# A recommender tower on one core: TensorE's order between the two Gram halves of a turn

## The chip, the cores and the metric

The kernel runs on one core of a Trainium2 chip. The metric is the time of one execution on the device, in microseconds (us). Engines are called TensorE (PE in the profile; PEld is its weight load), VectorE (DVE), ScalarE (ACT), GpSimd (POOL) and SyncE (SP, which only issues transfers; SPq and ACTq are the queues on which SP and ScalarE issue theirs).

## The reference

For each of 2048 samples there are 27 vectors of 128 numbers: the dense features and one row from each of 26 embedding tables. All pairwise dot products of the 27 vectors (351 of them) go with the dense features into a network of three layers.

```python
e = jnp.stack([tbl_0[ids[:, 0]], ..., tbl_25[ids[:, 25]]], axis=1)
combined = jnp.concatenate([dense[:, None, :], e], axis=1)      # 2048 x 27 x 128
interactions = jnp.einsum('bfd,bgd->bfg', combined, combined)
flat = interactions[:, iu0, iu1]                                # upper triangle
h = jnp.concatenate([dense, flat, dense], axis=1)               # 607 columns
h = jnp.maximum(h @ W_top1 + b_top1, 0.0)                       # 512
h = jnp.maximum(h @ W_top2 + b_top2, 0.0)                       # 256
y = h @ W_top3                                                  # 1
```

All is float32. Both biases are nonzero.

## The kernel before

The batch is cut into 8 turns (0 to 7) of 256 samples; a turn has two halves, b = 0 and b = 1, of 128 samples. There is no scheduler: each engine has its instructions written out in order, and semaphores tie the engines together. TensorE, VectorE and ScalarE run the middle turns in a loop, with the network of turn t - 1 inside turn t.

Vectors reach the chip in two ways. Ten tables of 1000 rows are kept on the chip and read by matmuls with one-hot columns ("lookups"): SP loads the ids (`load_ids`, L180), ScalarE spreads them into PSUM (`spread_ids`, L500), VectorE compares them with row numbers (`make_onehot`, L420, one instruction on 128x2048 elements), TensorE multiplies (`look_up`, L274, 16 matmuls), ScalarE copies the result into `vecT` (`move_lookup`, L522). The other 16 tables are gathered by GpSimd with one indirect transfer each for a half (L267); GpSimd waits until the transposes of the turn before have freed the rows (L266). TensorE transposes the gathered rows in packs of four (`transpose`, L289), and a pack is moved to `vecT` by ScalarE, except packs 1 and 3 of the second half, which VectorE moves (`V_PACKS`, L140). The packs of the second half use two PSUM banks in alternation (`pack_bank`, L150), so the transposes of pack 2 wait until pack 0 has been moved, those of pack 3 until pack 1 has (L294).

`gram(b)` (L313) makes the Gram matrices of a half: 256 matmuls of 27 columns into `psG`. ScalarE copies one half of `psG` out and VectorE the other (`gram`, L539 and L437, four copies each). Then SP sends the result in nine transfers to `terms` (`spread`, L194), after which ScalarE and VectorE split it into a high and a low part (`high_terms`, `low_terms`) for layer 1. In the last turn SP sends only five of the second half's nine, and ScalarE the other four, at the end of its turn (L639 to L642).

The network for 256 samples: `layer1(m, c)` (L322) is one of four chunks of 128 outputs, 12 matmuls; ScalarE adds the bias and rectifies (`relu1`, L553). `layer2(m, c, chunks)` (L342) makes one of two chunks from the four rectified ones and may be given some of them at a time; `relu2` (L558); `layer3` (L351) makes y, which ScalarE copies and stores (`store_y`, L563). Layer 1 chunks and layer 2 chunks alternate between two banks, `psM`.

TensorE's order in a turn (L380 to L396): lookups 0 to 6, first half's packs 0 and 1, lookup 7, packs 2 and 3, lookups 8 and 9; layer 1 chunk 0 of the older turn; first Gram; layer 1 chunks 1 to 3; second half's packs 0 and 1; the first half of layer 2 chunk 0; packs 2 and 3; the rest of layer 2; second Gram; layer 3. Behind the loop come layers 1, 2 and 3 of the last turn, with nothing between them.

VectorE's order in a turn (L478 to L490), which the change leaves alone: one-hots 3 to 8, `low_terms` of both halves, one-hot 9, the next turn's one-hots 0 to 2, its share of the first Gram, packs 1 and 3 of the second half, its share of the second Gram. SP's order (L224 to L240): ids, dense features (behind `low_terms`), three more ids loads, the spread of the first half, an ids load, the spread of the second half. ScalarE's order is in the listing (L607 to L642).

Of the kernel before, what the change touches and what calls it, by code (L numbers as in the profile page):

```python
# [42 lines left out]
CHUNKS1, CHUNKS2 = HIDDEN1 // P, HIDDEN2 // P  # L43
# [8 lines left out]
def build(nc, dense_t, gather_ids, lookup_ids, gather_tables, lookup_tables, w_terms, b1, w2, b2, w3, out):  # L52
# [4 lines left out]
    with ExitStack() as ctx:  # L57
# [83 lines left out]
        S_PACKS = [[k for k in range(PACKS) if k not in V_PACKS[b]] for b in range(2)]  # L141
# [131 lines left out]
        def _(pe):  # L273
# [39 lines left out]
            def gram(b):  # L313
                for h in range(2):
                    for g in range(GROUP):
                        for q in range(QUADS):
                            at = b * P + ROWS * q + GROUP * h + g
                            last = pe.matmul(psG[ROWS * q:ROWS * q + VECTORS, h, g * VECTORS:(g + 1) * VECTORS],  # L318
                                             vecT[:, at, :], vecT[:, at, :], start=True, stop=True)
                    last.then_inc(gram_ready, 1)  # L320

            def layer1(m, c):  # L322
                if c == 0:
                    pe.wait_ge(high_ready, m * 2 + 2)

                    pe.wait_ge(mlp_moved, m * STEPS)
                    pe.wait_ge(item_low, ITEMS)
                    pe.wait_ge(constants_in, 16 * 4)
                elif c >= 2:
                    pe.wait_ge(mlp_moved, m * STEPS + c - 1)  # L330
                w = slice(c * P, (c + 1) * P)
                o = psM[c % 2][:, 0:SPAN]
                for j in range(TERMS):
                    pe.matmul(o, w1_high[:, j, w], terms_high[:, :, j, :], start=j == 0, stop=False)  # L334
                    pe.matmul(o, w1_low[:, j, w], terms_high[:, :, j, :], start=False, stop=False)  # L335
                if c == 0:
                    pe.wait_ge(low_ready, m * 2 + 2)
                for j in range(TERMS):
                    last = pe.matmul(o, w1_high[:, j, w], terms_low[:, :, j, :], start=False, stop=j == TERMS - 1)  # L339
                last.then_inc(mlp_ready, 1)  # L340

            def layer2(m, c, chunks):  # L342

                pe.wait_ge(mlp_moved, m * STEPS + max(chunks[-1] + 1, CHUNKS1 - 1 + c))
                for k in chunks:
                    last = pe.matmul(psM[c % 2][:, 0:SPAN], w2s[:, k, c * P:(c + 1) * P], h1[:, k, :],  # L346
                                     start=k == 0, stop=k == CHUNKS1 - 1)
                if chunks[-1] == CHUNKS1 - 1:
                    last.then_inc(mlp_ready, 1)

            def layer3(m):  # L351
                for k in range(CHUNKS2):
                    pe.wait_ge(mlp_moved, m * STEPS + CHUNKS1 + k + 1)
                    last = pe.matmul(psM[0][0:1, 0:SPAN], w3s[:, k:k + 1], h2[:, k, :],  # L354
                                     start=k == 0, stop=k == CHUNKS2 - 1)
                last.then_inc(mlp_ready, 1)
# [3 lines left out]
            def lookups_and_packs(turn, first=False):  # L360
                for u in range(MID):
                    look_up(turn, u, first)
                transpose(turn, 0, 0, first)
                transpose(turn, 0, 1, first)
                look_up(turn, MID, first)
                for k in range(2, PACKS):
                    transpose(turn, 0, k)
                for u in range(MID + 1, LOOKUPS):
                    look_up(turn, u, first)
# [6 lines left out]
            gram_ready_to_go(0, 1)  # L376
            gram(1)

            FIRST, SECOND = range(CHUNKS1 // 2), range(CHUNKS1 // 2, CHUNKS1)
            with pe.Fori(1, TURNS) as turn:  # L380
                lookups_and_packs(turn)
                layer1(turn - 1, 0)
                gram_ready_to_go(turn, 0)
                gram(0)
                for c in range(1, CHUNKS1):
                    layer1(turn - 1, c)
                transpose(turn, 1, 0)
                transpose(turn, 1, 1)
                layer2(turn - 1, 0, FIRST)
                for k in range(2, PACKS):  # L390
                    transpose(turn, 1, k)
                layer2(turn - 1, 0, SECOND)
                layer2(turn - 1, 1, range(CHUNKS1))
                gram_ready_to_go(turn, 1)
                gram(1)
                layer3(turn - 1)  # L396

            last_turn = TURNS - 1
# [14 lines left out]
        def pack_places(b, k):  # L413
            n = pack_slots(k)
            return (vecT[:, b * P:(b + 1) * P, 1 + k * PACK:1 + k * PACK + n],
                    pack_bank(b, k)[:, 0:n * P].rearrange("d (s p) -> d p s", s=n))
# [82 lines left out]
        def _(act):  # L499
            def spread_ids(turn, q, first=False):  # L500

                if q >= 2:
                    act.wait_ge(onehot_ready, turn * LOOKUPS + 2 * (q - 1))
                elif not first:
                    act.wait_ge(onehot_ready, turn * LOOKUPS - 2 * ((COUPLES - 1 - q) % 2))
                n = min(2, LOOKUPS - 2 * q)
                act.wait_ge(ids_in[q % 2], turn * (16 * BANK_LOADS[q % 2]) + 16 * (q // 2 + 1))
                n = min(2, LOOKUPS - 2 * q)
                act.activation(psI[q % 2][:, 0:n, :], ids[q % 2][:, 0:n, :], ACT.Copy).then_inc(ids_spread[q % 2], 1)  # L509
# [25 lines left out]
            def pack(turn, b, k):  # L535
                act.wait_ge(pack_ready, turn * (2 * PACKS) + b * PACKS + k + 1)
                act.activation(*pack_places(b, k), ACT.Copy).then_inc(scalar_packs, 1)  # L537

            def gram(turn, b, first=False):  # L539
                if not first:  # L540

                    act.wait_ge(spread_in[b], turn * SPREAD)
                for h in range(2):
                    act.wait_ge(gram_ready, turn * 4 + 2 * b + h + 1)
                    for q in (0, 1):
                        last = move_gram(lambda to, of: act.activation(to, of, ACT.Copy), b, h, q)  # L546
                last.then_inc(scalar_gram, 1)
# [5 lines left out]
            def relu1(m, c):  # L553
                act.wait_ge(mlp_ready, m * STEPS + c + 1)
                act.activation(h1[:, c, :], psM[c % 2][:, 0:SPAN], ACT.Relu, bias=b1s[:, c:c + 1])\  # L555
                   .then_inc(mlp_moved, 1)

            def relu2(m, c):  # L558
                act.wait_ge(mlp_ready, m * STEPS + CHUNKS1 + c + 1)
                act.activation(h2[:, c, :], psM[c % 2][:, 0:SPAN], ACT.Relu, bias=b2s[:, c:c + 1])\  # L560
                   .then_inc(mlp_moved, 1)
# [45 lines left out]
            def one_turn(turn, more):  # L607
                for u in range(MID):
                    move_lookup(turn, u)
                    if u % 2 == 0 and 3 <= u // 2 + 2 < COUPLES:  # L610
                        spread_ids(turn, u // 2 + 2)
                high_terms(turn - 1, 0)
                high_terms(turn - 1, 1)
                pack(turn, 0, 0)
                pack(turn, 0, 1)
                move_lookup(turn, MID)
                if more:
                    spread_ids(turn + 1, 1)
                for k in range(2, PACKS):
                    pack(turn, 0, k)  # L620
                for u in range(MID + 1, LOOKUPS):
                    move_lookup(turn, u)
                    if u == MID + 1:
                        move_dense(turn)
                        if more:
                            spread_ids(turn + 1, 0)
                relu1(turn - 1, 0)
                gram(turn, 0)
                for c in range(1, CHUNKS1):
                    relu1(turn - 1, c)  # L630
                for k in S_PACKS[1]:
                    pack(turn, 1, k)
                if more:
                    spread_ids(turn + 1, 2)
                relu2(turn - 1, 0)
                relu2(turn - 1, 1)
                gram(turn, 1)
                store_y(turn - 1)
                if not more:  # L639
                    act.wait_ge(vector_gram, turn * 2 + 2)  # L640
                    for t in range(SP_TRIPLES, TRIPLES):
                        spread_triple(act, 1, t)  # L642

            with act.Fori(1, TURNS - 1) as turn:
                one_turn(turn, True)
# [62 lines left out]
```

## Time and profile before

| | us |
|---|---|
| median of 3 runs | 385.1 |
| lowest and highest run | 384.9, 387.53 |
| the profiled execution's own time | 385.19 |
| its span, first to last instruction | 383.4 |

Busy in the span: TensorE 337.1 us (88%), VectorE 251.8 (66%), GpSimd 252.1 (66%), ScalarE 187.9 (49%). A row of the timeline says: start, length, engine, line, operation, what it writes and reads, how many instructions were merged, and in brackets how long the engine was idle before and what ended this. Times in rows count from the start of the span. A matmul's record ends at a modelled time, so records of matmuls in a row overlap; their spacing is told by the starts. PEclk is the clock granted to TensorE as a share of 2.4 GHz.

### The profile page before, as it was taken

How to read it: one execution, taken by the hardware profiler on the slowest of the kernel's cores; microseconds unless marked ns; L12 is line 12 of the kernel's file. 1: busy time of each engine (PE TensorE's matmuls, PEld its weight loads, DVE VectorE, ACT ScalarE, POOL GpSimd, SP SyncE). 2: the span in 40 equal slices, each digit the busy share in tenths (PEclk: the TensorE clock that was granted, in tenths of full speed). 3: DMA queues.
4: the chain of work that ended last, by engine and by line, in shares of the span. 5: the costliest groups of instructions: out<-in, count | busy, mean ns of one | idle time of the engine just before them, and what ended most of it. 6: DMA issues, size and time to landing. Idle time of an engine off the chain costs nothing.

```text
span 383.4 us, 14123 instructions
## 1 busy us (share of the span) xinstructions
PE 337.1 (88%) x6176; PEld 312.0 (81%) x6176; DVE 251.8 (66%) x191; ACT 187.9 (49%) x327; POOL 252.1 (66%) x263
## 2 busy tenths in 40 slices
PE   0758758798999998999989999999999999999667
PEld 0758647798979987898979997998889997999465
DVE  2989773997439792797539792897379763963310
ACT  2466433366344743466434743475345643465322
POOL 2878877777777777777777777777777777700000
PEclk9969988899899999999999999999999999999959
DMA  6982533225233423234233433334233523210000
GB/s 245 396 243 70 166 126 104 74 81 151 62 97 101 112 89 84 80 90 144 64 90 99 117 82 103 83 93 122 68 96 90 147 58 94 75 27 9 21 13 0
DMA packets 22819, 38.96 MB, mean 102 GB/s; under 512 B 6920, under 2 KB 11664, under 8 KB 22800
## 3 DMA queue, kind: packets, MB, share of 16 engines
q1 hardware_dynamic: 14316, 21.24, 17.3%
q0 software_dynamic: 8192, 16.79, 16.6%
q10 hardware_dynamic: 292, 0.67, 0.5%
q8 instruction: 12, 0.20, 0.2%
q14 instruction: 7, 0.06, 0.0%
HBM read 35.52 MB, written 0.01 MB: 93 GB/s over the span
## 4 chain that ended last, share of the span: by engine, by line
PE 79%; issue 6%; DVE 5%; DMA 4%; ACT 2%; SPq 2%; ACTq 1%
PE psT L285 18%; PE psT L286 17%; PE psG L318 15%; PE psM L346 7%; PE psM L334 5%; PE psM L335 4%; PE psM L339 4%; DMA ids<-lookup_ids 4%; PE psT L299 4%; PE psG L299 3%; DVE onehot L428 3%; PE psM L354 2%; DVE table_low L453 1%; SPq L169 1%; ACT gsb L546 1%
## 5 line engine op out<-in xcount | busy, mean ns | idle before, releaser
L267 POOL DMA_INDIRECT rows<-tbl,idx x256 | 251.3, 982 | 83.9 <-issue 76.5
L428 DVE TENSOR_TENSOR onehot<-psI,row_number 128x2048 fp32r<-128x2048 f32 x80 | 178.6, 2282 | 36.2 <-ACT psI L509 22.1
L285 PE MATMUL psT<-onehot,table_high 128*128 128x256 f32 x640 | 162.7, 293 | 20.8 <-DVE table_low L453 12.3
L286 PE MATMUL psT<-onehot,table_low 128*128 128x256 f32 x640 | 159.7, 289 | 0.0
L285 PEld LDWEIGHTS psT<-onehot,table_high 128*128 128x128 f32 x640 | 126.7, 198 | 24.8 <-issue 18.1
L286 PEld LDWEIGHTS psT<-onehot,table_low 128*128 128x128 f32 x640 | 126.9, 198 | 0.0
L527 ACT ACTIVATE vecT<-psT 128x256 f32<-128x256 f32 x80 | 55.6, 698 | 67.3 <-PE psT L286 64.9
L318 PE MATMUL psG<-vecT 128*27 128x27 f32 x4096 | 59.3, 195 | 15.8 <-issue 8.4
L409 DVE COPY gsb<-psG 27x432 f32<-27x432 f32 x64 | 38.8, 606 | 51.0 <-PE psG L318 45.5
L318 PEld LDWEIGHTS psG<-vecT 128*27 128x27 f32 x4096 | 48.3, 105 | 28.8 <-issue 25.4
L546 ACT ACTIVATE gsb<-psG 27x432 f32<-27x432 f32 x64 | 33.3, 521 | 54.7 <-PE psG L318 49.4
L334 PE MATMUL psM<-terms_high,w_high 128*128 128x256 f32 x128 | 35.5, 306 | 6.8 <-ACT terms_high L551 6.8
L335 PE MATMUL psM<-terms_high,w_low 128*128 128x256 f32 x128 | 34.3, 297 | 0.0
L509 ACT ACTIVATE psI<-ids 128x512 f32<-128x512 int32 x40 | 27.3, 683 | 11.8 <-DMA ids<-lookup_ids 11.7
L334 PEld LDWEIGHTS psM<-terms_high,w_high 128*128 128x128 f32 x128 | 26.6, 208 | 7.6 <-ACT terms_high L551 7.3
L346 PE MATMUL psM<-h,w2s 128*128 128x256 f32 x128 | 30.2, 380 | 0.7 <-ACT h L555 0.7
L555 ACT ACTIVATE h<-psM,b1s 128x256 f32<-128x256 f32 x32 | 15.2, 474 | 27.5 <-PE psM L339 27.4
L335 PEld LDWEIGHTS psM<-terms_high,w_low 128*128 128x128 f32 x128 | 26.5, 207 | 0.0
L346 PEld LDWEIGHTS psM<-h,w2s 128*128 128x128 f32 x128 | 23.1, 190 | 3.4 <-ACT h L555 0.8
L435 DVE COPY vecT<-psT 128x512 f32<-128x512 f32 x16 | 11.1, 692 | 21.2 <-PE psT L299 21.2
L339 PE MATMUL psM<-terms_low,w_high 128*128 128x256 f32 x128 | 21.8, 295 | 0.0
L537 ACT ACTIVATE vecT<-psG 128x512 f32<-128x512 f32 x32 | 19.8, 692 | 0.0
(28 smaller groups left out, 171.1 us busy)
## 6 DMA issues: line engine op xcount, KB each, us to landing
ids<-lookup_ids SPq DMA_DIRECT2D x40, 256.0 KB, 3.9
rows<-tbl,idx POOLq DMA_INDIRECT x256
stage<-tbl SPq DMA_DIRECT2D x7, 512.0 KB, 11.0
stage<-w_terms SPq DMA_DIRECT2D x5, 256.0 KB, 2.7
gsb<-tbl SPq DMA_DIRECT2D x2, 512.0 KB, 7.5
terms<-dense_t SPq DMA_DIRECT2D x8, 128.0 KB, 2.5
terms<-gsb SPq DMA_DIRECT2D x15, 39.0 KB
terms<-gsb SPq DMA_DIRECT2D x15, 36.0 KB
```

The source lines that it names most:

```text
L267: pool.indirect_dma_start(out=rows[b][:, s, :], out_offset=None, in_=table, in_offset=bass.IndirectOffsetOnAxis(ap=idx[:, 2 * turn + b, s: ...
L285: pe.matmul(o, table_high[u][:, k, :], hot, start=k == 0, stop=False)
L286: last = pe.matmul(o, table_low[u][:, k, :], hot, start=False, stop=k == BLOCKS - 1)
L318: last = pe.matmul(psG[ROWS * q:ROWS * q + VECTORS, h, g * VECTORS:(g + 1) * VECTORS], vecT[:, at, :], vecT[:, at, :], start=True, stop=True)
L334: pe.matmul(o, w1_high[:, j, w], terms_high[:, :, j, :], start=j == 0, stop=False)
L335: pe.matmul(o, w1_low[:, j, w], terms_high[:, :, j, :], start=False, stop=False)
L339: last = pe.matmul(o, w1_high[:, j, w], terms_low[:, :, j, :], start=False, stop=j == TERMS - 1)
L346: last = pe.matmul(psM[c % 2][:, 0:SPAN], w2s[:, k, c * P:(c + 1) * P], h1[:, k, :], start=k == 0, stop=k == CHUNKS1 - 1)
L409: return move(gsb[ROWS * b:ROWS * b + VECTORS, :, at:at + GROUP], psG[ROWS * q:ROWS * q + VECTORS, h, 0:GROUP * VECTORS] .rearrange("f (g ...
L428: dve.tensor_tensor(onehot[u % HOTS][:, :, :], psI[n][:, u % 2, :].unsqueeze(1).to_broadcast([P, BLOCKS, SPAN]), row_number[:, :].unsqueez ...
L527: act.activation(vecT[:, :, 1 + GATHERS + u], psT[u % 2][:, 0:SPAN], ACT.Copy)\
L546: last = move_gram(lambda to, of: act.activation(to, of, ACT.Copy), b, h, q)
```

## The change

Within a turn TensorE takes the second half's packs and Gram matrices earlier, with layer 1 chunks 1 and 2 between the packs; layer 1 chunk 3, all of layer 2 and layer 3 follow the second Gram. Layer 2 is no longer split. ScalarE's order is changed to match: it moves pack 0, rectifies chunk 1, moves pack 2, rectifies chunk 2, copies the second Gram, rectifies chunk 3 and both chunks of layer 2. VectorE, SP and GpSimd keep their order.

```diff
-            FIRST, SECOND = range(CHUNKS1 // 2), range(CHUNKS1 // 2, CHUNKS1)
             with pe.Fori(1, TURNS) as turn:
                 lookups_and_packs(turn)
                 layer1(turn - 1, 0)
                 gram_ready_to_go(turn, 0)
                 gram(0)
-                for c in range(1, CHUNKS1):
-                    layer1(turn - 1, c)
                 transpose(turn, 1, 0)
                 transpose(turn, 1, 1)
-                layer2(turn - 1, 0, FIRST)
+                layer1(turn - 1, 1)
                 for k in range(2, PACKS):
                     transpose(turn, 1, k)
-                layer2(turn - 1, 0, SECOND)
-                layer2(turn - 1, 1, range(CHUNKS1))
+                layer1(turn - 1, 2)
                 gram_ready_to_go(turn, 1)
                 gram(1)
+                layer1(turn - 1, 3)
+                for c in range(CHUNKS2):
+                    layer2(turn - 1, c, range(CHUNKS1))
                 layer3(turn - 1)
...
                 relu1(turn - 1, 0)
                 gram(turn, 0)
-                for c in range(1, CHUNKS1):
-                    relu1(turn - 1, c)
-                for k in S_PACKS[1]:
+                for c, k in enumerate(S_PACKS[1]):
                     pack(turn, 1, k)
+                    relu1(turn - 1, 1 + c)
                 if more:
                     spread_ids(turn + 1, 2)
+                gram(turn, 1)
+                relu1(turn - 1, 3)
                 relu2(turn - 1, 0)
                 relu2(turn - 1, 1)
-                gram(turn, 1)
                 store_y(turn - 1)
```

## Rows read from the trace of the kernel before

**Rows 1.** Stretch of turn 4: length, each engine's busy time, clock, DMA share, GB/s.

```profile
197.83:239.45 41.62, 40.71 (x774) 37.79 (x773) 29.60 (x23) 21.91 (x40) 31.56 (x34) 1.00 0.34 96
```

**Rows 2.** Waits of TensorE, 112.7 to 360.4 us: total, times, longest.

```profile
PE psG L318 <- issue: 2.3, 7, 0.4
```

**Rows 3.** Timeline of TensorE in turn 4, from the first Gram on.

```profile
220.37 3.83 PE L318 MATMUL psG<-vecT 128*27 128x27 f32 x256
224.13 0.39 PE L334 MATMUL psM<-terms_high,w_high 128*128 128x256 f32 x1
...
228.55 1.04 PE L299 MATMUL psT<-ident,rows 128*128 128x128 f32 x8
229.42 1.03 PE L346 MATMUL psM<-h,w2s 128*128 128x256 f32 x4
...
233.85 4.80 PE L318 MATMUL psG<-vecT 128*27 128x27 f32 x256
238.49 1.02 PE L354 MATMUL psM<-h,w3s 128*1 128x256 f32 x4
```

**Rows 4.** Timeline of VectorE in turn 4.

```profile
219.56 6.68 DVE L428 TENSOR_TENSOR onehot<-psI,row_number 128x2048 fp32r<-128x2048 f32 x3 [2.84 <-ACT psI L509]
226.28 2.46 DVE L409 COPY gsb<-psG 27x432 f32<-27x432 f32 x4
229.62 0.69 DVE L435 COPY vecT<-psT 128x512 f32<-128x512 f32 x1 [0.88 <-PE psT L299]
```

**Rows 5.** First Gram's end to VectorE's last copy, L409, seven turns: length first.

```profile
96.97:99.72 2.75, 2.42 (x4) 0.50 0.28 77
...
347.50:349.06 1.56, 1.53 (x3) 1.00 0.00 0
sum 27.35, DVE 16.05; mean DVE 2.29
```

**Rows 6.** Timeline of TensorE behind the loop: layers 2 and 3 alone.

```profile
376.58 3.69 PE L346 MATMUL psM<-h,w2s 128*128 128x256 f32 x16 [0.66 <-ACT h L555]
380.20 1.23 PE L354 MATMUL psM<-h,w3s 128*1 128x256 f32 x4
```

**Rows 7.** Second Gram, L318, as stretches: turns 1, 2, 7, sum of seven, turn 0.

```profile
108.12:111.75 3.63, 3.26 (x256) 2.74 (x256) 1.00 0.53 126
148.94:154.62 5.68, 4.33 (x256) 3.35 (x256) 1.00 0.44 116
...
357.20:359.41 2.21, 2.21 (x256) 2.21 (x256) 1.00 0.00 0
sum 30.98, PE 26.13 PEld 21.31; mean PE 3.73 PEld 3.04
...
58.03:64.51 6.48, 5.21 (x256) 4.10 (x256) 0.86 0.36 100
```

**Rows 8.** Timeline of SP: nine transfers of the first Gram, turns 4, 1, 0.

```profile
228.81 6.89 SPq L174 DMA_DIRECT2D terms<-gsb  x9
...
99.79 6.89 SPq L174 DMA_DIRECT2D terms<-gsb  x9
...
55.21 7.00 SPq L174 DMA_DIRECT2D terms<-gsb  x9
```

**Rows 9.** Timeline of ScalarE at the end of the last turn.

```profile
360.73 0.37 ACT L567 ACTIVATE y<-psM 1x256 f32<-1x256 f32 x1
...
361.40 3.63 ACTq L174 DMA_DIRECT2D terms<-gsb  x4
```

**Rows 10.** TensorE's wait in turn 1's lookups, and the stretches after it.

```profile
71.65 0.38 PE L285 MATMUL psT<-onehot,table_high 128*128 128x256 f32 x1 [2.35 <-ACT vecT L527]
...
73.00:76.40 3.40, 3.40 (x18) 3.40 (x18) 3.40 (x2) 1.17 (x2) 2.48 (x4) 0.50 0.27 74
76.40:80.00 3.60, 3.60 (x32) 3.60 (x32) 3.28 (x3) 1.50 (x3) 2.80 (x3) 1.00 0.42 130
```

**Rows 11.** GpSimd's gathers on the page: busy, mean ns, idle before them.

```profile
L267 POOL DMA_INDIRECT rows<-tbl,idx x256 | 251.3, 982 | 83.9 <-issue 76.5
```

## The prediction, made before the changed kernel ran

> **What bounds the kernel now.** I began with the stretches of one turn each, cut where a turn's lookups begin. In the stretch of turn 4 TensorE is busy for 40.71 of 41.62 us, VectorE for 29.60 and ScalarE for 21.91 [rows 1]. Next I read the waits of TensorE alone, from the lookups of turn 2 to the layer 3 of the loop's last turn: the only row is 2.3 us of "issue" in seven pieces, all in the Gram matrices; no other engine and no transfer is ever waited for [rows 2]. So from turn 2 on the kernel lasts as long as TensorE's instruction stream, and whatever stands still in this stream is added to the time.
>
> Then I read TensorE's timeline between the two Grams of turn 4 [rows 3]. First Gram at 220.37, layer 1 chunks 1 to 3 at 224.13, four packs of transposes with the first half of a layer 2 chunk between them from 228.55, the rest of layer 2, second Gram at 233.85, layer 3 at 238.49. VectorE tells why this order runs without a hole [rows 4]: it makes the next turn's first three one-hots from 219.56 on (6.68 us), and only then, at 226.28, copies out its part of the first Gram, for 2.46 us. Its first pack of the second half follows at 229.62. The three chunks of layer 1 cover this lateness: three chunks take 228.55 - 224.13 = 4.42 us, so the transposes arrive at 228.55, just before VectorE's copies end at 228.74.
>
> **(a) The third and fourth pack meet a late VectorE.** In the new order the transposes of packs 0 and 1 follow the first Gram at once (0.87 us, from 228.55 to 229.42 in the old place), then layer 1 chunk 1 (4.42 / 3 = 1.47), then pack 2 (0.43). Pack 3 is reached 2.77 us after the first Gram. It writes the bank of pack 1 and waits until VectorE has moved pack 1 out, and VectorE, whose order the diff leaves alone, does that behind its Gram copies. From the end of the first Gram to the end of these copies it is 27.35 us in turns 1 to 7, 2.75 of them in turn 1 and 1.56 in turn 7 [rows 5], so 23.04 us in turns 2 to 6. To each I add the pack's 0.69 us [rows 4] and an estimated 0.1 until TensorE starts. The waits sum to 23.04 + 5 x 0.79 - 5 x 2.77 = 13.1 us, 2.2 to 2.9 a turn. In turn 1 it is 2.75 + 0.79 - 2.77 = 0.8, but the clock there was at half (0.50 in the row), so TensorE arrives later: 0 to 0.8, I take 0.4. In turn 7 there are no one-hots to make ahead and no wait. Behind the waiting transposes stands all of TensorE's queue, the next turn's lookups at its end, and nothing later in the turn has slack to give back [rows 2]. Term: +13.5.
>
> **(b), (c) The layers stand back to back.** Layer 2 now comes right after layer 1 chunk 3, and needs ScalarE's rectified copy of that chunk; layer 3 comes right after layer 2 and needs that of chunk 1 of layer 2. Before, transposes and the second Gram lay between. The old kernel has this order once, behind the loop: there TensorE idles 0.66 us ahead of layer 2, and layer 3 takes 1.23 us [rows 6] in place of 1.02 [rows 3]. The idle time counts from a modelled end; in dense running the next instruction starts 0.17 us ahead of it (1.04 us busy, next start after 0.87 [rows 3]), so I take 0.8 for the first and 0.21 for the second: 7 turns x 1.0 = +7.1 us (6.1 with the bare 0.66). The cover of the first is thin: ScalarE copies the second Gram out before it can rectify chunk 3, and its last copy should end about when chunk 3 does. If it is late, some tenths a turn come on top.
>
> **(d) The second Gram itself.** 256 tiny matmuls, limited by how they are issued, not by columns. In turn 7, when GpSimd has no gathers left, it takes 2.21 us; in turn 1, with gathers, 3.63; in turns 2 to 6, 5.68 in the first and 30.98 - 3.63 - 2.21 = 25.14 together, a mean of 5.03 [rows 7]. What these five have and turn 1 lacks is SP: in turn 4 its nine transfers of the first Gram are issued from 228.81 to 235.70, over the beginning of the second Gram, in turn 1 from 99.79 to 106.68, before it starts at 108.12 [rows 8]. In the new order that Gram starts 0.79 + 0.43 + 1.47 = 2.7 us after VectorE's copies, and SP issues for 7.0 us after them, so 4.3 us of issuing lie over it. Turn 0 has nearly this picture: SP issues from 55.21 on for 7.0 us, the Gram starts at 58.03 and takes 6.48 [rows 7, 8]. Bounds: 5.03 (nothing changes) and 6.48; I take 6.0, nearer to turn 0. That is 5 x 0.97 = 4.9, in turn 1 6.0 - 3.63 = 2.4, and in turn 7, without gathers, 1.0 (0 to 1.3). Term: +8.2 (0 to 11.4).
>
> **(e) The tail.** The last turn's Gram ends earlier, so SP's five transfers start earlier. But ScalarE issues the other four, and it does so behind the copy and store of y [rows 9], which wait for layer 3. This end of the chain moves with layer 3 and gains nothing, except that the copy of y no longer waits behind ScalarE's Gram copies (the second Gram gave way to layer 3 at 359.41 [rows 7], which took some 1.0 us, and the copy began at 360.73): -0.3. No other transfer moves against its queue: the spread of the second half and the ids loads behind it on SP come earlier relative to the next lookups, which nobody waited for; GpSimd gets its rows free earlier. ScalarE's later rectifications of layer 2 are (b) and (c).
>
> **(f) The clock.** In turn 1's lookups TensorE waited 2.35 us once, at 69.3, and from about 73.0 the granted clock stood at 0.50 (1.2 instead of 2.4 GHz) for 3.40 us, in which 18 matmuls ran, against 32 in the 3.60 us after it [rows 10]. A fall costs 3.40 x (1 - 0.1125 / 0.189) = 1.4 us where dense work follows, less where the issue-limited Gram does. The five waits of (a) are about as long, in an equally dense surrounding. Bounds: no fall, or two a turn (one behind the wait, one behind the slower Gram). I take four falls at 1.1: +4.4.
>
> Sum: 13.5 + 7.1 + 8.2 - 0.3 + 4.4 = 32.9 us. The profiled execution's own time is 385.19 us (span 383.4 and 1.8 around it), 0.1 above the median of 385.1 from which I count: **418.0 us**, slower by 8.5%.
>
> **Rivals.**
>
> Lighter: the clock never falls and the second Gram is as long as before, because it was the matmuls ahead of it and not SP's issues that slowed it. Then (d) and (f) go: 385.2 + 13.5 + 7.1 - 0.3 = **405.5**. For it: Grams of 5.03 us on average left the clock at 1.00 in turns 2 to 6, and SP's part in them is only read from three rows. Against it: turn 0's 6.48, at a clock of 0.86 [rows 7].
>
> Heavier: the clock falls twice in each of turns 1 to 6, 12 x 1.4 = 16.8 in place of 4.4: **430.4**. For it: the row of the 2.35 us wait, and a second Gram that becomes longer and sparser. Against it: one such row is all there is, and falls beside the Gram cost less. [...]
>
> Not slower: GpSimd's pause falls on the Grams. Its 256 gathers take 251.3 busy and 76.5 us of issue time between them [rows 11], 1.28 each, 41 us for the 32 of a turn; in a turn of 46 us it must pause for some 5, until TensorE frees rows. If that pause covered both Grams, the first would fall from 3.76 [rows 3] to about 2.21 (-1.55) and the second by 2.07 (the same share of 5.03), five turns 18.1 us, and (d) and (f) vanish: 385.2 + 20.3 - 18.1 = **387.4**, within 1%. It decides where GpSimd waits: it does so for the first gather of a half-turn, whose rows the first-half transposes free in the midst of the lookups, and from there 32 gathers run on across both Grams. So the pause should lie in the lookups, where TensorE doesn't mind.
>
> Nothing: the same instructions in another order, 385. [Rows 2] speak against it: there is no wait to trade.
>
> **How the numbers follow.** Forecast 418 (410 to 425): 0.60. Lighter: 0.17. Heavier: 0.15. Not slower: 0.05, some of it below 381. Nothing: 0.03. The range 404 to 431 takes in lighter and heavier, and leaves out 0.08 and the far ends. A change of 1% is about what a measurement of this kernel can tell from none: slower by more 0.92, within 0.05, faster 0.03.
>
> **What would show it.** In the new profile: a TensorE wait ended by VectorE's pack ahead of transposes, 2.2 to 2.9 us, in turns 2 to 6 and not in turn 7; a wait of 0.6 to 0.8 ahead of layer 2 in all turns, ended by the rectified chunk 3; second Grams of about 6 us; stretches at clock 0.50 in some turns after those waits; a tail as long as before. I am wrong if pack 3's transposes don't wait, which needs VectorE's Gram copies some 2.6 us earlier, or if the second Grams get shorter.

## The result and the profile after

The changed kernel takes 423.0 us (median of 4 runs, 421.5 to 424.6) against 385.6 us of the kernel before on the same chip: 1.096 times as long, 95% interval 1.090 to 1.103. The forecast was 418.0 us in a range of 404 to 431. The profiled execution took 421.82 us, with a span of 420.0 us; that of before was 383.4, so 36.6 us are to be found. Of the experiments' runs further down, one of e5 (413.96 us) was in a slower state of the chip and is left out.

TensorE's waits come first, from the lookups of turn 2 to the layer 3 of the loop's last turn (total, times, longest; "issue" is time in which the engine waited for nothing that the profile shows):

```profile
PE psT L299 <- DVE vecT L434: 12.2, 5, 2.5
PE psG L318 <- issue: 4.4, 13, 0.4
PE psM L346 <- ACT h L554: 3.5, 6, 0.6
```

The same stretch of before had one row, 2.3 us of issue [rows 2]. Now transposes wait for VectorE's pack, once in each of turns 2 to 6, and layer 2 waits for ScalarE's rectified chunk, once in each of turns 2 to 7. Over the whole span the two rows are

```profile
PE psT L299 <- DVE vecT L434: 12.8, 6, 2.5
...
PE psM L346 <- ACT h L554: 4.7, 8, 0.7
```

Each has one wait more in turn 1; the eighth wait of layer 2 is the old one behind the loop [rows 6].

Timeline of TensorE in turn 4, from the end of the first Gram on; single layer 1 matmuls are left out:

```profile
240.77 1.09 PE L299 MATMUL psT<-ident,rows 128*128 128x128 f32 x8
...
243.14 0.60 PE L299 MATMUL psT<-ident,rows 128*128 128x128 f32 x4
246.14 0.66 PE L299 MATMUL psT<-ident,rows 128*128 128x128 f32 x4 [2.40 <-DVE vecT L434]
...
248.16 2.88 PE L318 MATMUL psG<-vecT 128*27 128x27 f32 x120
251.44 0.32 PE L318 MATMUL psG<-vecT 128*27 128x27 f32 x10 [0.40 <-issue]
252.02 3.23 PE L318 MATMUL psG<-vecT 128*27 128x27 f32 x126 [0.26 <-issue]
...
257.71 3.72 PE L346 MATMUL psM<-h,w2s 128*128 128x256 f32 x16 [0.56 <-ACT h L554]
261.36 1.23 PE L354 MATMUL psM<-h,w3s 128*1 128x256 f32 x4
```

Pack 3 starts 3.00 us after pack 2 instead of 0.43. What it waits for is seen on VectorE in the same turn, in the order that [rows 4] have too: Gram copies until 245.36, then the pack until 246.08. SP begins its nine transfers as those copies end, and they lie over the Gram that starts at 248.16:

```profile
242.90 2.46 DVE L408 COPY gsb<-psG 27x432 f32<-27x432 f32 x4
245.39 0.69 DVE L434 COPY vecT<-psT 128x512 f32<-128x512 f32 x1
```

```profile
245.43 6.89 SPq L174 DMA_DIRECT2D terms<-gsb  x9
```

The second Gram as stretches of turns 1 to 7 (length first, then busy times, granted clock, DMA share, GB/s), to be held against [rows 7]:

```profile
103.22:110.19 6.97, 5.92 (x256) 4.35 (x256) 0.92 0.47 112
153.55:159.59 6.04, 4.67 (x256) 3.56 (x256) 1.00 0.40 116
201.58:207.44 5.86, 4.48 (x256) 3.54 (x256) 1.00 0.51 119
248.16:255.18 7.02, 5.89 (x256) 4.66 (x256) 0.80 0.46 115
296.14:302.84 6.70, 5.47 (x256) 4.27 (x256) 0.80 0.44 105
344.47:351.09 6.62, 5.12 (x256) 3.80 (x256) 1.00 0.38 101
387.83:390.86 3.03, 3.03 (x256) 2.91 (x256) 1.00 0.13 31
sum 42.24, PE 34.58 PEld 27.09; mean PE 4.94 PEld 3.87
```

All seven are longer; the sum was 30.98. The granted clock (third number from the right) falls within some of them. It stood at 0.50 in five stretches of turns 1 to 6; two of them:

```profile
150.00:153.41 3.41, 3.40 (x16) 3.38 (x16) 0.69 (x1) 0.00 (x0) 2.50 (x4) 0.50 0.22 57
...
252.40:255.81 3.41, 3.34 (x125) 2.88 (x125) 1.74 (x3) 1.57 (x3) 2.49 (x4) 0.50 0.54 137
```

The first begins as the wait of turn 2 ends (turn 3's begins within the wait); the second lies at the end of a long Gram (likewise in turns 1 and 5). Turn 6 had none.

### The profile page after: what moved, and what is told of

The parts are those of the page before. It is cut to its first block, busy times and chain, and to the rows that moved or that the text cites. A ratio compares the mean times of both kernels' runs of the same rounds, so it can differ in the third digit from the quotient of the medians.

```text
span 420.0 us, 14116 instructions
## 1 busy us (share of the span) xinstructions
PE 354.7 (84%) x6176; PEld 320.9 (76%) x6176; DVE 251.6 (60%) x191; ACT 188.5 (45%) x327; POOL 251.7 (60%) x263
## 4 chain that ended last, share of the span: by engine, by line
PE 52%; issue 17%; DVE 13%; DMA 10%; ACT 4%; SPq 2%; ACTq 1%; DVEq 0%
PE psG L318 11%; PE psT L285 10%; PE psT L286 10%; DMA ids<-lookup_ids 9%; PE psM L346 7%; DVE onehot L427 6%; PE psM L334 3%; DVE gsb L408 3%; PE psM L335 3%; PE psT L299 3%; PE psM L339 2%; PE psM L354 2%; DVE terms_low L456 1%; ACT psI L508 1%; DVE table_low L452 1%
## 5 line engine op out<-in xcount | busy, mean ns | idle before, releaser
L318 PE MATMUL psG<-vecT 128*27 128x27 f32 x4096 | 67.9, 199 | 18.6 <-issue 10.9
L318 PEld LDWEIGHTS psG<-vecT 128*27 128x27 f32 x4096 | 54.3, 108 | 33.0 <-issue 27.3
L334 PE MATMUL psM<-terms_high,w_high 128*128 128x256 f32 x128 | 37.9, 323 | 6.3 <-ACT terms_high L550 6.3
L335 PE MATMUL psM<-terms_high,w_low 128*128 128x256 f32 x128 | 35.4, 304 | 0.0
L508 ACT ACTIVATE psI<-ids 128x512 f32<-128x512 int32 x40 | 27.2, 681 | 13.5 <-DMA ids<-lookup_ids 13.3
L299 PE MATMUL psT<-ident,rows 128*128 128x128 f32 x128 | 21.2, 308 | 12.9 <-DVE vecT L434 12.8
L299 PEld LDWEIGHTS psT<-ident,rows 128*128 128x128 f32 x128 | 15.7, 155 | 15.5 <-DVE vecT L434 14.2
L335 PEld LDWEIGHTS psM<-terms_high,w_low 128*128 128x128 f32 x128 | 27.5, 215 | 0.0
```

Of the source, the lines that this page charges most:

```text
L299: last = pe.transpose(pack_bank(b, k)[:, s * P:(s + 1) * P], rows[b][:, k * PACK + s, :], ident[:, :])
```

## The experiments

Times are medians; the kernel before, run beside them on the same chip, took 385.3 us for the first four, 385.7 for the next three, 386.6 for the last two.

**e1: SP's transfers kept away from the second Gram.** The changed kernel with two waits more on SP:

```diff
+                if more:
+                    sp.wait_ge(scalar_gram, turn * 2 + 2)
+                    sp.wait_ge(vector_gram, turn * 2 + 2)
                 spread(turn, 0)
```

> The changed kernel, but in turns 1 to 6 SP holds the nine transfers of the first Gram back until the second Gram has been copied out. Theory S (SP's issuing over the second Gram stretches it): the second Grams of turns 1 to 6, 5.9 to 7.0 us in the changed kernel, fall to about 3.7, the length of the first Grams; 6 x 2.8 = 17 us go, and 2 more with the clock falls behind them: about 404 us. The waits ahead of pack 3 stay at 12.8 us in total. Theory M (the Gram is slow because layer 1 stands right ahead of it, or because of its place): Grams stay above 5.8 us, 423 us.

Measured: 405.6 us. The second Grams of turns 2 to 6 (first and last shown) are as short as first Grams; turn 1 has 5.03, with part of it at half clock and a hole of 1.54 us that the profile puts down to issue. The waits at pack 3 stay, 11.5 us in turns 2 to 6.

```profile
153.29:156.91 3.62, 3.32 (x256) 2.82 (x256) 1.00 0.19 54
...
330.08:333.85 3.77, 3.37 (x256) 2.84 (x256) 1.00 0.21 52
sum 23.34, PE 19.95 PEld 17.09; mean PE 3.33 PEld 2.85
```

So 17.4 us of the changed kernel's time hang on SP's nine transfers lying over the Gram, 15.9 of them in the Grams themselves (42.24 - 3.03 - 23.34). A part of that the kernel before paid too, as its Grams of 5.03 us lay under the end of SP's issuing [rows 7, 8]. The matmuls ahead of the Gram are the same as in the changed kernel, which rules M out.

**e2: the wait at pack 3 alone taken away.** ScalarE moves all packs:

```diff
-        V_PACKS = [[], list(range(1, PACKS, 2))]
+        V_PACKS = [[], []]
...
-                for c, k in enumerate(S_PACKS[1]):
-                    pack(turn, 1, k)
+                for c in range(2):
+                    pack(turn, 1, 2 * c)
+                    pack(turn, 1, 2 * c + 1)
                     relu1(turn - 1, 1 + c)
```

> The changed kernel, but ScalarE moves all packs of the second half, so that pack 3's transposes no longer depend on VectorE. Theory V (the wait at pack 3 is VectorE's lateness alone): that wait falls from 12.8 us in total to under 2, and the clock falls behind it go. With S on top, the second Gram now starts as VectorE's copies end, under all 7 us of SP's issuing: 7 to 8 us long, net about 415 us. With M, Grams stay at 6.5: about 408 us.

Measured: 419.4 us, only 3.6 less, though the wait is gone from the list altogether. The Grams of turns 1 to 6 now lie under SP's issuing almost from end to end and take 44.75 / 6 = 7.5 us, as S said; the clock, which I had let recover, stood at 0.50 for up to 10.2 us on end, from the last part of a Gram on:

```profile
245.60:253.45 7.85, 5.79 (x256) 4.29 (x256) 0.94 0.31 77
...
339.78:347.76 7.98, 6.08 (x256) 4.46 (x256) 0.81 0.30 79
sum 44.75, PE 35.10 PEld 26.17; mean PE 5.85 PEld 4.36
...
153.65:163.85 10.20, 9.35 (x37) 7.63 (x36) 1.21 (x2) 1.99 (x4) 7.76 (x9) 0.50 0.39 100
```

V held for the wait, S for the Grams. The time is 4 us above the 415 expected. Of what the missing wait saves, 44.75 - (42.24 - 3.03) = 5.5 us went back into the Grams of turns 1 to 6. The rest fits the clock, 0.92 on average over turns 2 to 6 of the profiled execution against 0.97 in the changed kernel, but no run here tests that by itself. So a wait can be cover: TensorE's 2.5 us at pack 3 had kept the Gram out of the first part of SP's issuing.

**e3: only the packs early.** The second Gram goes back behind layer 2, on TensorE and on ScalarE:

```diff
-                gram_ready_to_go(turn, 1)
-                gram(1)
                 layer1(turn - 1, 3)
                 for c in range(CHUNKS2):
                     layer2(turn - 1, c, range(CHUNKS1))
+                gram_ready_to_go(turn, 1)
+                gram(1)
                 layer3(turn - 1)
```

> The changed kernel, but the second Gram goes back behind layer 2; only the packs stand early, layer 1 chunk 3 and layer 2 back to back. The waits at pack 3 (12.8 us) and ahead of layer 2 (about 0.8 a turn) stay, the one inside layer 3 goes (0.2 a turn). Theory S: SP is done issuing when the second Gram starts, so it takes about 3.7 us in turns 1 to 6, and the time is about 403 us. Theory M: with layer 2 ahead of it the Gram takes 5.0 us as in the kernel before: about 411 us.

Measured: 401.3 us. The Grams take 22.02 / 6 = 3.67 us, shorter than in the kernel before (5.03 in turns 2 to 6), since SP is now done first (in turn 4 at 243.56, and the Gram starts at 244.56). The waits at pack 3 stand at 12.3 us in turns 2 to 6.

```profile
sum 22.02, PE 19.85 PEld 16.80; mean PE 3.31 PEld 2.80
```

**e4: the kernel before with VectorE's copies earlier.** TensorE's and ScalarE's old order; on VectorE

```diff
                 if more:
-                    for u in range(HOTS):
-                        make_onehot(turn + 1, u)
+                    make_onehot(turn + 1, 0)
                 gram(turn, 0)
+                if more:
+                    make_onehot(turn + 1, 1)
                 for k in V_PACKS[1]:
                     pack(turn, 1, k)
+                if more:
+                    make_onehot(turn + 1, 2)
                 gram(turn, 1)
```

> The kernel before, with only VectorE's order changed: next turn's one-hot 0, its copies of the first Gram, one-hot 1, packs 1 and 3, one-hot 2, its copies of the second Gram. SP's nine transfers then start about 3 us earlier and are issued before the second Gram begins. Theory S: second Grams of turns 2 to 6 fall from 5.0 to about 3.7 us, 6.6 us in all: about 379 us. Theory M: 385 us.

Measured: 378.3 us, 0.984 of the kernel before (0.980 to 0.988): it beats both. SP's issuing in turn 4 ends at 228.15 and the Gram starts at 229.23:

```profile
221.26 6.89 SPq L174 DMA_DIRECT2D terms<-gsb  x9
```

```profile
229.23:233.18 3.95, 3.55 (x256) 2.92 (x256) 1.00 0.51 122
...
sum 22.60, PE 20.46 PEld 17.16; mean PE 3.41 PEld 2.86
```

Five Grams of turns 2 to 6 take 22.60 - 3.66 = 18.9 us in place of 25.14: 6.2 of the 7.0 us gained.

**e5: the changed kernel with VectorE's copies earlier.** As e4, but packs 1 and 3 ahead of one-hot 1.

> The changed kernel, with VectorE's order changed: next turn's one-hot 0, its copies of the first Gram, packs 1 and 3, one-hots 1 and 2, its copies of the second Gram. As in e2 the wait at pack 3 goes; but SP's nine transfers start 3 us earlier too, so that only some 3.8 us of issuing lie over the second Gram, not 7. Theory S: Grams of about 6.2 us in turns 1 to 6 (7.4 in e2), 12.8 us of waits and 2 of clock falls go, about 407 us. Rival W (TensorE's wait was only the form that another lateness took, and returns elsewhere, as the small gain of e2 could be read): not below 415 us.

Measured: 409.2 us. No wait for VectorE is left in turns 2 to 6, only layer 2's 3.5 us and 3.2 of issue; Grams of turns 1 to 6 of 38.59 / 6 = 6.4 us. Rival W falls. The time is 2 us above the 407 expected; the Grams, 6.4 in place of 6.2, make 1.4 of it, and the rest I have not followed.

**e6: e5 and e1 together. e7: e6 with layer 1 chunk 3 ahead of the second Gram.** In e7, on TensorE (and ScalarE's `relu1` likewise):

```diff
+                layer1(turn - 1, 3)
                 gram_ready_to_go(turn, 1)
                 gram(1)
-                layer1(turn - 1, 3)
                 for c in range(CHUNKS2):
```

> e5 and e1 together: the changed order of TensorE, VectorE's copies first, SP's first spread behind the second Gram. No wait at pack 3, Grams of about 3.7 us. What is then left of the change against e4 (378.3 us) is the back-to-back layers, 7 x 1.0 us, and in turn 7 the Gram under SP's issuing, 0.8 us. Theory: about 386 us. Rival W: 392 us or more, with a new wait of TensorE in the loop.

> e6 with layer 1 chunk 3 ahead of the second Gram, so that ScalarE rectifies it under the Gram. The wait ahead of layer 2 (0.8 us a turn from start to start) goes in all seven turns, the one inside layer 3 (0.2) stays: 5.6 us below e6, about 381 us. Rival: ScalarE's wait for the spread of ids behind VectorE's later one-hot 1 holds its copies of the Gram up, and less than 3 us are gained.

Measured: 388.8 and 382.5 us. In e6 the one wait of TensorE from the lookups of turn 2 on is layer 2's:

```profile
PE psM L349 <- ACT h L559: 3.7, 6, 0.7
```

e7 has it no more, and is 6.3 us below e6 (5.6 expected). So (b) is worth about what the start-to-start count said, and the rival given for e7 falls. e6 came out 2.8 us above what I expected; 1.4 of it is turn 1's Gram, 5.06 us against 3.66 in e4, with a hole of 0.94 us that the profile puts down to issue and whose cause I have not followed. e7 is 0.993 of the kernel before (0.990 to 0.996) and 4 us above e4: with the waits and SP's transfers out of the way the new order costs nothing any more, but no run shows that it gains more than VectorE's edit alone.

**e8, e9: issues or bytes?** Both are e4 with transfers added on SP behind the first chunk of layer 2, in turns 1 to 6, eight of half a KB or one of 256 KB; nobody reads what they bring.

```diff
+                    sp.wait_ge(mlp_ready, turn * STEPS - STEPS + CHUNKS1 + 1)
...
+                    for n in range(8):
+                        sp.dma_start(scratch[:, n, :].rearrange("p (a s) -> p a s", a=2), lookup_ids[0:2, 0:2, 0:32])\
+                          .then_inc(scratch_in, 16)
                 spread(turn, 1, TRIPLES if more else SP_TRIPLES)
```

> e4 (Grams of 3.5 to 3.9 us free of SP) with eight transfers of half a KB each added on SP, issued from the end of layer 2's first chunk on, 1.7 us ahead of the second Gram, in turns 1 to 6. Their results are not used. If it is SP's issuing that slows the Gram, the second Grams grow to about 5.5 us, though nearly no bytes move. If it is the traffic of the transfers, they stay at 3.7.

> e4 with one load of 256 KB on SP added at the same place (its result is not used): one issue, over before the Gram starts, and its bytes move for some 4 us, half of it under the Gram. If it is the issuing, the Grams stay within 0.3 us of e4's; if it is the traffic, they grow by 0.5 us or more.

One run each: 382.4 and 379.9 us (e4: 378.3). Timeline of SP and the Gram of turn 4 in e8, then the Gram of turn 4 and the sum in e9:

```profile
231.75 2.38 SPq L238 DMA_DIRECT2D scratch<-lookup_ids  x8
...
232.16:236.76 4.60, 3.94 (x256) 3.08 (x256) 1.00 0.44 106
```

```profile
231.33:235.12 3.79, 3.38 (x256) 2.83 (x256) 1.00 0.67 190
...
sum 22.84, PE 20.49 PEld 17.22; mean PE 3.41 PEld 2.87
```

With 190 GB/s instead of 122 over it the Gram of e9 is as short as in e4 (22.84 for six, 22.60 there), so bytes alone are not what it suffers from. Eight tiny transfers lengthen it, to 25.36 / 6 = 4.2 us and 4.60 in turn 4 (3.95 in e4). The size I gave was too large: an issue of these took 0.30 us, not the 0.77 of a Gram transfer, so that only 2.0 us of issuing lay over this Gram. By which way SP's issuing reaches TensorE stays open, and so does what the Gram transfers themselves, of up to 39 KB each, add to it.

## Why the prediction was right, and where it was off

| term | foreseen | found | from |
|---|---|---|---|
| (a) wait at pack 3 | 13.5 | 13.8 | 12.8 idle + 6 x 0.17 of overlapped ends |
| (b) layer 2 behind chunk 3 | 5.6 | 5.2 | 4.7 - 0.66 idle, + 7 x 0.17; 6.3 by e6 and e7 |
| (c) within layer 3 | 1.5 | 1.5 | 1.23 against 1.02 in seven turns |
| (d) second Gram | 8.2 | 11.3 | 42.24 - 30.98 |
| (e) tail | -0.3 | -0.5 | last wait for terms 6.31, before 6.8 |
| (f) clock | 4.4 | about 3 | five falls in turns 1 to 6; the one in turn 1's layer 1 of before is gone |
| sum | 32.9 | 34.2 | of 36.6; 2.4 not followed piece by piece |

(a) The mechanism held turn by turn: waits in turns 2 to 6 of up to 2.5 us, none in turn 7, a short one in turn 1. VectorE's order, which the change leaves alone, fits a TensorE that comes three chunks of layer 1, 4.4 us, later.

(b), (c) as worked out; ScalarE was in time for chunk 3, so the thin cover held: in turn 4 its Gram copies end at 256.34 and it rectifies chunk 3 from 257.18.

(d) is the term that was mis-sized. The step "I take 6.0, nearer to turn 0" put the Gram of turns 2 to 6 below its upper bound of 6.48; they took (42.24 - 6.97 - 3.03) / 5 = 6.45, turn 1 6.97. So the whole term came out at its upper bound, 11.3 of 11.4, and these 3.1 us are the largest part of the 5 us between forecast and result. What was right is the cause, which three rows had suggested: lengths go with SP's issuing over the Gram, 3.7 without (e1, e3, e4), 6.5 with 3 to 4 us of it (the changed kernel; in turn 4 from 248.16 to 252.32), 7.5 with all 7 us (e2).

(e) The tail gained nothing from the earlier Gram, for the reason given. Timeline of ScalarE at the end of turn 7: its four transfers stand behind layer 3's y.

```profile
398.03 0.37 ACT L566 ACTIVATE y<-psM 1x256 f32<-1x256 f32 x1 [0.68 <-PE psM L354]
398.43 0.23 ACTq L568 DMA_DIRECT2D y_out<-y  x1
398.70 3.58 ACTq L174 DMA_DIRECT2D terms<-gsb  x4
```

(f) Five falls where four were taken, but two only behind the waits of (a), with dense work after them (1.4 us each by [rows 10]), and three at the end of long Grams, where less is lost (an estimate of 0.5 each, some of which (d) has counted already); the fall in turn 1's layer 1 of before [rows 5] is gone, 1.4 back. The fall of [rows 10] is gone too, but turn 0's two last 6.83 us each in place of 3.41; these are not counted here. This holds for one execution: the mean granted clock of the four runs lay between 0.931 and 0.951, and the profiled one has the 0.951. That the term came near is in part luck. That the clock's price belongs to (a) and (d), not to the order as such, is seen where both are absent: no stretch at 0.50 from turn 2 to the end of the loop in e4, e6 and e7. With long Grams and no wait it fell in five (e2) and in four (e5) of the turns 2 to 6.

The rivals. "Lighter" fell with e1: SP's transfers, not the matmuls ahead, lengthen the Gram. "Heavier" is half true: the clock fell in five of six turns, once each, not twice. In turns 2 to 6 five nearly equal waits, 2.40 to 2.50 us, had two falls right behind them; in e3 five of 2.12 to 2.67 us had four, in e1 five of 2.02 to 2.61 us had one. The Trainium skill (TensorE: Matmul & The Clock Gate, section "HAM oscillation — how this bites in real kernels") tells of a loop whose waits for transfers, about 3 to 5 us, lower the clock in every pass. The waits here are shorter, and they lower it in some passes only. "Not slower" put GpSimd's pause on the Grams; the pause came and lay where the forecast had it, in the lookups, behind the first half's transposes. GpSimd's waits in the changed kernel (before: 0.6, 2, 0.3):

```profile
POOL rows L267 <- PE psG L299: 29.9, 5, 8.1
```

"Nothing" fell with the measured time.

## What to carry to other kernels

An order written by hand on one engine is matched to the lateness of the others: before moving work forward on the bound engine, look at when each engine that it waits for gets there, in the turn as it is, and add up what stands between. In this kernel the Gram's tiny matmuls are best placed where SP issues no transfers: an edit on VectorE alone, which made SP start earlier, gave 7 us. And a wait that is removed may have been cover for something worse behind it, so the stretch behind it wants a look too.

## What was not expected of the hardware

SP's nine Gram transfers slow a dense run of tiny matmuls by 0.5 to 0.7 us for each us of issuing that lies over them while GpSimd's gathers run (turn 6, at whole clock: 6.62 against 3.77 in e1, with some 4 us of it; e2: 7.5 against 3.7 with 7 us, in part at half clock). It was less in two other cases, some 0.3 for each us: 3.03 against 2.21 [rows 7] in turn 7, without gathers and under SP's issuing from end to end, and 4.60 against 3.95 with e8's tiny loads, for 2.0 us of issuing. How much of it is due to the gathers, no run tests. SP in turn 7 of the changed kernel:

```profile
384.73 6.90 SPq L174 DMA_DIRECT2D terms<-gsb  x9
```

The wider matmuls under the same issuing hardly feel it: in turn 4 pack 3's transposes and a chunk of layer 1 take 248.16 - 246.14 = 2.0 us, against 0.43 + 1.47 [rows 3]. And a load of 256 KB under the same Gram costs nothing that shows (e9, one run). In e2 the clock stayed at half for 10.2 us on end, from the last part of a Gram of 7 to 8 us on, in three of the turns 2 to 6, three times as long as behind the single waits.
